# Splitting an expert's second matrix on ScalarE and GpSimd, and releasing the sums' buffer by the landings

**Trace summary.** One profiled execution on the slowest core, in us unless ns is written; L12 is line 12 of the kernel. 1 busy time (PEld: TensorE's weight loads), 2 busy tenths in 40 slices (PEclk: granted clock), 3 DMA queues, 4 the chain that ended last, 5 costly groups with the idle time before them and its releaser, 6 DMA issues. The chain is left out here.

```text
span 685.9 us, 18998 instructions
## 1 busy us (share of the span) xinstructions
PE 588.5 (86%) x6006; PEld 494.1 (72%) x6006; DVE 434.2 (63%) x1190; ACT 430.7 (63%) x1072; POOL 296.6 (43%) x327
## 2 busy tenths in 40 slices
PE   2689999999999999999873999999989889987950
PEld 2457777877777877788653888888868768776840
DVE  6957778777787777788867664554533525325327
ACT  4468787887788788788735674565736346473330
POOL 7303344434333443445550057805546445555420
PEclk9889999999999999999985799999999999999995
DMA  8536557675555566642022023133651625623228
GB/s 231 148 84 150 150 144 178 183 199 129 135 139 140 143 147 147 147 104 72 2 83 101 2 79 138 62 99 103 166 160 42 170 56 145 170 46 92 62 64 303
DMA packets 106392, 84.27 MB, mean 123 GB/s; under 512 B 42535, under 2 KB 100133, under 8 KB 106222
## 3 DMA queue, kind: packets, MB, share of 16 engines
q1 hardware_dynamic: 103374, 75.59, 42.5%
q0 software_dynamic: 2976, 8.16, 3.7%
HBM read 50.45 MB, written 28.30 MB: 115 GB/s over the span
## 5 line engine op out<-in xcount | busy, mean ns | idle before, releaser
L950 PE MATMUL ps<-ident,probs 112*125 112x112 f32 x768 | 193.1, 278 | 2.3 <-POOL probs L546 1.4
L751 ACT ACTIVATE probs<-probs,negmax 112x375 f32<-112x375 f32 x256 | 154.9, 608 | 25.8 <-DVE negmax L1246 25.8
L801 ACT ACTIVATE arena<-ps,b 128x256 f32<-128x256 f32 x192 | 79.3, 464 | 123.7 <-PE ps L1084 123.7
L950 PEld LDWEIGHTS ps<-ident,probs 112*125 112x125 f32 x768 | 139.4, 188 | 23.9 <-issue 8.6
L1097 PE MATMUL ps<-w,arena 128*128 128x256 f16 x1152 | 134.5, 279 | 17.5 <-DVE arena L1387 17.5
L1246 DVE CUSTOM_DVE_ANT_0 probs<-ps,neg 112x375 f32<-112x375 f32 x256 | 137.2, 538 | 12.7 <-issue 10.5
L1097 PEld LDWEIGHTS ps<-w,arena 128*128 128x128 f16 x1152 | 114.5, 100 | 34.7 <-issue 15.0
L546 POOL TENSOR_TENSOR probs<-probs,gp_in 112x375 f32<-112x375 f32 x64 | 58.7, 917 | 180.7 <-ACT probs L751 180.6
L1253 DVE TENSOR_TENSOR arena<-ps,gpT 125x336 f32<-125x336 f32 x192 | 97.0, 505 | 46.7 <-PE ps L950 46.2
L1387 DVE TENSOR_TENSOR arena<-arena 128x512 f16<-128x512 f32 x96 | 74.9, 801 | 47.1 <-ACT arena L806 46.5
L1084 PE MATMUL ps<-probs,w 128*128 x816 | 92.1, 273 | 0.6
(11 more groups left out here) (169 smaller groups left out, 818.6 us busy)
## 6 DMA issues: line engine op xcount, KB each, us to landing
k_scratch<-kT SPq DMA_DIRECT2D x96, 93.8 KB
kst<-k_scratch SPq DMA_DIRECT2D x64, 140.6 KB, 3.6
w1s<-in_L_ffn_ew_dram SPq DMA_DIRECT2D x8, 1024.0 KB, 6.3
w2s<-in_L_ffn_ew_dram SPq DMA_DIRECT2D x8, 1024.0 KB, 5.5
x_sent<-y_sb SPq DMA_DIRECT2D x12, 516.0 KB, 5.1
ctx_in<-in_ctx_dram SPq DMA_DIRECT2D x16, 375.0 KB
arena<-y_back SPq DMA_DIRECT2D x7, 512.0 KB, 7.4
q_scratch<-qT SPq DMA_DIRECT2D x24, 112.0 KB
```

Of the source, the lines that this page charges most:

```text
L751: act.activation(probs[:, n % PROBS], probs[:, n % PROBS], ACT.Exp, bias=negmax[:, p, n:n + 1], scale=-1.0, accum_out=rowsum[:, p, ORDER[n ...
L801: act.activation(hid32[:, f], ps[:, f // 2 % 4, f % 2 * TILE:(f % 2 + 1) * TILE], ACT.Relu, bias=b1[:, f, e:e + 1]).then_inc(h_relu, 1)
L950: mm = pe.transpose(ps[0:KP, PT[n % 2], c * S:(c + 1) * S], probs[:, n % PROBS, c * KP:(c + 1) * KP], ident[0:S, 0:S])
```

**Starting point.**

- median of 3 runs: 686.02 us (683.68 to 689.46)
- profiled execution, own time: 687.74 us
- profiled execution, span: 685.9 us
- granted TensorE clock, mean share of full: 0.946
- PE busy: 588.5 us (86%)
- DVE busy: 434.2 us (63%)
- ACT busy: 430.7 us (63%)
- POOL busy: 296.6 us (43%)

**Task.**

```python
normed = hidden_states * jax.lax.rsqrt(var + 1e-08) * norm_weight
shared = jnp.maximum(normed @ sw1 + sb1, 0.0) @ sw2 + sb2
flat = normed.reshape(-1, d)                      # T = 1792 tokens, d = 256
probs = jax.nn.sigmoid(flat @ router_w.T)         # E = 8 experts
scores, idx = jax.lax.top_k(probs, 2)
w = scores / (jnp.sum(scores, axis=-1, keepdims=True) + 1e-06)
comb = comb.at[jnp.arange(T)[:, None], idx].add(w)
h = jnp.maximum(jnp.einsum('td,edh->teh', flat, ew1) + eb1[None, :, :], 0.0)   # H = 1024
eo = jnp.einsum('teh,eho->teo', h, ew2) + eb2[None, :, :]
routed = jnp.einsum('teo,te->to', eo, comb)
return shared + routed.reshape(b, s, -1)
```

**Change tried.** The high half of a second matrix is made by ScalarE, in the queue after the split of the first matrix and behind a wait for the last sums of the expert ahead (`y_mm`). The low half stays with GpSimd, without its wait for the first hidden tile. The load of the next second matrix is issued before the tiles of an expert instead of after them. `y_free` is gone: VectorE and the final load wait for the DMAs' own count `y_out`, to which two small stores at the start give the first 32.

```diff
--- before.py
+++ after.py
@@ -208,7 +208,7 @@
         w1_hi, w1_lo, w2_hi, w2_lo = sem("w1_hi"), sem("w1_lo"), sem("w2_hi"), sem("w2_lo")
         xT_in, words_sent = sem("xT_in"), sem("words_sent")
         h_mm, h_relu, h_hi, h_split = sem("h_mm"), sem("h_relu"), sem("h_hi"), sem("h_split")
-        y_mm, y_made, y_out, y_free = sem("y_mm"), sem("y_made"), sem("y_out"), sem("y_free")
+        y_mm, y_made, y_out = sem("y_mm"), sem("y_made"), sem("y_out")
         word_made, dest_cmp = sem("word_made"), sem("dest_cmp")
         back_in = [sem(f"back_in{n}") for n in range(NT // BACK)]
         mixed, out_done = sem("mixed"), sem("out_done")
@@ -216,7 +216,7 @@
         block = st.enter_context(nc.Block())
 
 
-        SC_FREE, PROBS_FREE, PT_FREE, AT_FREE, O_FREE, Y_FREE = 2, PROBS, 2, 2, 2, 1
+        SC_FREE, PROBS_FREE, PT_FREE, AT_FREE, O_FREE, Y_FREE = 2, PROBS, 2, 2, 2, 16 * TILE // P
 
         def bank(n, rows, cols):
             return ps[0:rows, n, 0:cols]
@@ -438,6 +438,7 @@
                 first = end
                 if e + 2 < E:
                     load_up(e + 2)
+                    load_down(e + 2)
                 end = sp.value_load(tile_of[0:1, e + 1:e + 2], min_val=e + 1, max_val=RT)
                 with sp.Fori(first, end) as r:
                     used, landed, named = sp.compute_val(NF * r + NF * (ST + 1)), sp.compute_val(16 * r + 32), sp.compute_val(2 * r + 1)
@@ -449,17 +450,15 @@
                     sp.wait_ge(in_x[0], 16)
                     sp.wait_ge(dest_cmp, named)
                     load_words(r + 1)
-                if e + 2 < E:
-                    load_down(e + 2)
             turned, sent = sp.compute_val(end * 16 + 32), sp.compute_val(end * 16 + 16)
             sp.wait_ge(in_x[0], 16)
             sp.wait_ge(xT_in, turned)
             sp.wait_ge(in_x[0], 16)
             sp.wait_ge(words_sent, sent)
 
-            done = sp.compute_val(end + Y_FREE)
+            done = sp.compute_val(end * Y_FREE + Y_FREE)
             sp.wait_ge(in_x[0], 16)
-            sp.wait_ge(y_free, done)
+            sp.wait_ge(y_out, done)
             for n in range(NT // BACK):
                 sp.dma_start(back[:, n * BACK:(n + 1) * BACK].rearrange("p i c d -> p i (c d)"),
                              y_back[YPAD + n * BACK * 2 * P:YPAD + (n + 1) * BACK * 2 * P].rearrange("(i p c) d -> p i (c d)", p=P, c=2)
@@ -523,6 +522,9 @@
             context_high(1, 1, 1, ND, slice(0, KC))
             context_low(1, 1)
             pool.memset(zero, 0.0).then_inc(sent_zero, 1)
+            pool.wait_ge(sent_zero, 1)
+            for a in range(TILE // P):
+                pool.dma_start(y_back[2 * a:2 * a + 2], y_sb[0:2, 0]).then_inc(y_out, 16)
             pool.memset(tri[:, :], 0.0).then_inc(consts, 1)
             pool.wait_ge(consts, 5)
             pool.affine_select(out=tri[:, :], in_=tri[:, :], compare_op=ALU.is_ge, fill=1.0,
@@ -613,10 +615,8 @@
 
             def split_down(n, p):
 
-                pool.wait_ge(in_w2, 16 * n + 16)
                 for k in range(W2_CUTS):
                     cut = slice(k * NF // W2_CUTS, (k + 1) * NF // W2_CUTS)
-                    pool.tensor_copy(w2[:, p, HI, cut], w2s[:, cut]).then_inc(w2_hi, 1)
                     pool.wait_ge(w2_hi, 2 + W2_CUTS * (n - 1) + k)
                     pool.tensor_tensor(w2[:, p, LO, cut], w2s[:, cut], w2[:, p, HI, cut], ALU.subtract).then_inc(w2_lo, 1)
 
@@ -632,25 +632,20 @@
             pool.wait_ge(h_split, NF // 2 * (ST - 2))
             split_down(1, 1)
             pool.wait_ge(tiles_made, 1)
+            end = pool.value_load(tile_of[0:1, 0:1], min_val=0, max_val=RT)
             for e in range(E):
-                first = pool.value_load(tile_of[0:1, e:e + 1], min_val=e, max_val=RT)
+                first = end
                 end = pool.value_load(tile_of[0:1, e + 1:e + 2], min_val=e + 1, max_val=RT)
                 if e + 1 < E:
-                    turned = pool.compute_val(NF // 2 * first + NF // 2 * (ST + 1))
-                    pool.wait_ge(consts, 4)
-                    pool.wait_ge(h_split, turned)
                     split_down(e + 2, e % 2)
                 with pool.Fori(first, end) as r:
 
-                    made, gone = pool.compute_val(2 * r + 2 * ST + 4), pool.compute_val(32 * r + 32)
+                    made = pool.compute_val(2 * r + 2 * ST + 4)
                     pool.wait_ge(consts, 4)
                     pool.wait_ge(y_made, made)
                     for a in range(TILE // P):
                         pool.indirect_dma_start(y_back[:, :], bass.IndirectOffsetOnAxis(ap=dest[:, a:a + 1], axis=0),
                                                 y_sb[:, a], None).then_inc(y_out, 16)
-                    pool.wait_ge(consts, 4)
-                    pool.wait_ge(y_out, gone)
-                    pool.sem_inc(y_free, 1)
 
 
         @block.scalar
@@ -795,6 +790,13 @@
                 act.wait_ge(in_w1, 16 * n + 16)
                 act.activation(w1[:, p, HI], w1s[:, :, :], ACT.Copy).then_inc(w1_hi, 1)
 
+            def split_down_high(n, p):
+
+                act.wait_ge(in_w2, 16 * n + 16)
+                for k in range(W2_CUTS):
+                    cut = slice(k * NF // W2_CUTS, (k + 1) * NF // W2_CUTS)
+                    act.activation(w2[:, p, HI, cut], w2s[:, cut], ACT.Copy).then_inc(w2_hi, 1)
+
             def activate(i, e):
                 for f in range(NF):
                     act.wait_ge(h_mm, NF * i + (f | 1) + 1)
@@ -808,6 +810,7 @@
             activate(0, E)
             split_high(1, 1)
             activate(1, E)
+            split_down_high(1, 1)
             act.wait_ge(dve_ask, 4)
             act.activation(top[:, 6:8], top[:, 6:8], ACT.Exp, scale=-1.0).then_inc(act_gave, 1)
             with act.Fori(2, ST) as i:
@@ -818,6 +821,10 @@
                 first = end
                 if e + 1 < E:
                     split_high(e + 2, e % 2)
+                    summed = act.compute_val(2 * first + 2 * ST)
+                    act.wait_ge(in_x[0], 16)
+                    act.wait_ge(y_mm, summed)
+                    split_down_high(e + 2, e % 2)
                 end = act.value_load(tile_of[0:1, e + 1:e + 2], min_val=e + 1, max_val=RT)
                 with act.Fori(first, end) as r:
                     activate(r + ST, e)
@@ -1378,7 +1385,6 @@
 
 
             dve.sem_inc(y_made, 2)
-            dve.sem_inc(y_free, Y_FREE)
 
             def split_hidden(i):
                 for g in range(NF // 2):
@@ -1437,7 +1443,7 @@
                 with dve.Fori(first, end) as r:
                     split_hidden(r + ST)
                     dve.wait_ge(words_sent, 16 * r + 16)
-                    dve.wait_ge(y_free, r + Y_FREE)
+                    dve.wait_ge(y_out, r * Y_FREE + Y_FREE)
 
                     dve.scalar_tensor_tensor(dest[:, :], words[:, :, 1], float(E - e), words[:, :, 0], ALU.not_equal, ALU.add).then_inc(dest_cmp, 1)
                     dve.wait_ge(dest_cmp, 2 * r + 1)
```

**After the run.** New time over old: 1.0162, so slower.

The changed kernel takes 697.21 us (median of 10 runs, 693.12 to 698.43) against 685.48 us of the kernel before (10 runs too): a ratio of 1.0162 with a 95% interval of 1.0137 to 1.0186. The profiled execution took 693.22 us, with a span of 691.0 us and a mean granted clock of 0.950. Executions of the changed kernel differ with that clock: one of 698.13 us had 0.939.

What follows compares the result with a forecast made beforehand. TensorE was taken to set the expert stage's pace. 686.0 us less 20.4 of gaps and slow passes plus 2 for ScalarE's copies gave 667.6; perhaps 2 us from five earlier tiles made it 666, range 660 to 675.

Steps and rivals of the forecast that it cites:

- GpSimd's four subtractions: Second matrix's low halves per expert: some 5 to 6 us after sending preceding sums, done before the next, about 10.5 us later.
- What bounds the stage: Expert stage: TensorE sets the pace, 10.48 us per tile of two passes; last twelve tiles take 146.2 us for 125.8.
- 20.4 us of gaps and slow passes: Last twelve tiles of the expert stage: TensorE's time beyond its work, all counted as gained by the change.
- The chain that made the old gaps: Expert's first tile: GpSimd splits before sending sums, VectorE waits 62.9 us for their buffer, TensorE then waits 14.8 us.
- the 7.93 us: GpSimd's wait before 517.78 us, ahead of its split, taken as a wait for the second matrix to land.
- ScalarE's four copies: High halves at an expert's head: 2.5 us, charged at 0.3 us for each of seven experts, 2 us.
- The 20 us of gain: Expert stage: the 20.4 us of TensorE's gaps and slow passes in the last twelve tiles, which the change should remove.
- The rival named in the forecast: Second matrix lands late, ScalarE inherits GpSimd's wait before its split: about 714 us; slower by over 1% given 0.04.
- The 48 us: Loss if ScalarE inherited GpSimd's 7.93 us wait in six experts, against some 20 us gained.

**Why the prediction was wrong.**

The forecast was 666 us (660 to 675) for a kernel of 686; measured were 697.2 us, a ratio of 1.0162 (1.0137 to 1.0186), slower instead of faster. The main cause: GpSimd's four subtractions for the second matrix, which the change leaves without a break and puts beside VectorE's work on the hidden tile, shut VectorE out for their whole 4.5 us, once in each of six experts. One VectorE subtraction then takes 5.20 us instead of 0.69, and TensorE stands for 3.5 us. With nothing but a wait between those four subtractions the kernel took 670.1 us; with them moved behind VectorE's work, 665.4 us; with them left out, 664.8 us.

**What bounds the stage: right.** TensorE sets the pace, and the forecast counted 20.4 us of gaps and slow passes in the last twelve tiles. With GpSimd's subtractions out of VectorE's way, the 17 tiles take 180.2 us, where 17 times 10.48 us would be 178.2 and the kernel before took 203.7.

**The chain that made the old gaps: right in the main, with rows misread.** GpSimd's split stood ahead of the sending of the sums, and VectorE waited 62.9 us in eleven waits for the buffer. After the change that wait has no row at all. But the 7.93 us for which GpSimd stood before a split, at 517.78 us, were not a wait for the second matrix. Its load was issued at 505.0 us and landed 5.3 us later, while GpSimd waited for the landing of the sums that it had sent (L653, from 506.0 to 516.2 us):

```profile
L653 POOLq EVENT_SEMAPHORE  x1: 10215/10215/10215, 506.0 to 506.0; - x1
```

```profile
L322 SPq DMA_DIRECT2D w2s<-in_L_ffn_ew_dram x1: 378/378/378, 505.0 to 505.0; - x1
...
DMA to landing us min/median/max: 5.3/5.3/5.3
```

And not each of VectorE's eleven waits lasted over a pass of 5.24 us: seven did, and only five of the eleven, some 37 us, came behind a split; in the other six nothing but the landing of the sums stood ahead. None of this enters the sum that gave 666 us.

**ScalarE's four copies: right.** The forecast gave them 2.5 us per expert and almost no cost to the end. They took 2.19 us, and ScalarE had the second high half ready 0.03 us before VectorE started on it. Putting the high halves back on GpSimd, with all else as changed, gave 665.7 us, the same as the 665.4 us of the kernel that keeps them on ScalarE with the low halves later. So no run shows a gain from ScalarE's making them. What the move did harm is that it took away GpSimd's waits between the subtractions: with such waits put in, and the copies still on ScalarE, the kernel took 670.1 us.

**GpSimd's four subtractions: the step that failed.** The forecast said that GpSimd "keeps four subtractions, some 5 to 6 us, just after sending the preceding sums, and is free before the next are ready". GpSimd's readiness was right, and their length was near (4.48 us). It asked only whether GpSimd would be done in time, and put nothing into the sum for what its running does to VectorE, which in just that stretch makes the low halves on which TensorE waits. The missing term, from the trace: six gaps of 3.51 to 3.54 us are 21.2 us, and the slow passes behind four of them (36 matmuls in 5.65 to 5.77 us instead of 4.10) are 6.6 us. Together 27.7 us, of the 29.6 us by which the 17 tiles are longer than with the subtractions left out (209.8 and 180.2 us). The 20 us of gain were there, and this took them and more.

**It could have been read before.** In the kernel before, VectorE's same subtraction took 0.69 us as a rule and up to 1.65 us, the long ones while GpSimd split a matrix. Its timeline from 492 us on, with GpSimd splitting from 490.28 to 499.09:

```profile
492.17 1.05 DVE L1387 TENSOR_TENSOR arena<-arena 128x512 f16<-128x512 f32 x1 [2.35 <-ACT arena L806]
493.56 1.24 DVE L1387 TENSOR_TENSOR arena<-arena 128x512 f16<-128x512 f32 x1 [0.34 <-ACT arena L806]
```

There GpSimd made each high half itself and waited for it before the low half, so a break came within at most two instructions. The change took the copies out, and with them the breaks: by the time GpSimd had sent the sums, ScalarE had finished all four high halves and no wait was left to stop it. Missing waits alone don't decide it, though: from GpSimd's second subtraction on, the first expert of the changed kernel has none either, and there VectorE's subtractions got in between GpSimd's, at 1.64 us each.

**The engines that meet.** VectorE's subtraction reads two operands from SBUF, and so does GpSimd's. The Trainium skill, page "SBUF — State Buffer", section "Who interferes with whom", says that a VectorE instruction with two SBUF inputs contends with a GpSimd instruction that reads SBUF. The traces agree on who meets whom: with GpSimd's subtractions moved behind VectorE's, VectorE's addition of the sums, with one operand in PSUM, ran inside GpSimd's stretch in its usual 0.42 us. The Trainium skill, page "SBUF — State Buffer", section "Terms", says that the lock on the port pair that these two engines share is held for the full instruction, and that the loser is blocked. With waits between GpSimd's subtractions the size agrees: at most 1.89 us for VectorE, one GpSimd instruction of about 1.2 us and its own 0.69. Without them the block lasted for four instructions in six experts, and for one at a time in the first expert, where a VectorE instruction had held up GpSimd first. With the subtractions moved, a small two-operand instruction of VectorE was let in after the first of the four. What decides between these cases, and why a wait lets VectorE in, was not tested; that it does so in the six experts is shown.

**The rival named in the forecast did not come.** It was a late landing of the second matrix that ScalarE would inherit, at about 714 us. The 48 us were worked out from the 7.93 us, which were a wait for the landing of sums and not of the matrix. The load took 5.4 us to land (median), and ScalarE's idle time before its copies was 8.8 us in five waits, at most 1.8 us. The slower side came by another way.

**What to carry to other kernels.**

When work stays on GpSimd while other work leaves it, look at which VectorE instructions with two SBUF operands now run beside it, and whether GpSimd's instructions come one behind another without a wait; price the whole unbroken stretch as what VectorE can lose (here it lost it in six of the seven experts that have such a stretch). If it lies on the critical path, move it to where VectorE waits for something else (here 665.4 us instead of 697.2), or break it up with waits (670.1 us). An engine that "is done in time" isn't free: what it blocks while it runs belongs in the sum.

**What the runs showed of the hardware that I had not expected.**

- Four GpSimd subtractions of 128 x 512 in a row held up one VectorE subtraction for all of their 4.48 us (5.20 us in place of 0.69) in six of the seven experts that have such a stretch. In the remaining one, the first expert, where GpSimd had first been held up by VectorE, the two took turns without any wait, at 1.64 us for each VectorE subtraction. A wait of GpSimd for its own last result between them cut the 5.20 us to at most 1.89 us.
- The delay goes both ways: with breaks, GpSimd's four subtractions took 5.86 us instead of 4.48.
- After 3.5 us without matmuls TensorE's granted clock averaged 0.71 over the next 5.6 us in one expert, and 36 matmuls took 5.65 us; after an equal pause in another expert the clock stayed at 1.00, and they took 4.10 us:

```profile
630.70:634.60 3.90, 3.90 (x36) 3.51 (x37) 1.46 (x5) 0.00 (x0) 0.00 (x0) 1.00 0.04 1
```
